# An attention and feed-forward layer whose four compute engines each get an explicit order of work

### What does this kernel compute?

```python
x = x + _layernorm(_L0_attn_ref(_layernorm(x), Wq, bq, Wk, bk, Wv, bv, Wo, bo))
x = x + _layernorm(_L0_ffn_ref(_layernorm(x), gate_W, gate_b, wi_W, wi_b, wo_W, wo_b, lora_A, lora_B))
...
q, k = (rope(q), rope(k))
att = jnp.einsum('bhqd,bhkd->bhqk', q, k) / scale
att = jax.nn.softmax(jnp.where(mask, att, -jnp.inf), axis=-1)
y = jnp.einsum('bhqk,bhkd->bhqd', att, v)
return y.transpose(0, 2, 1, 3).reshape(b, t, N_EMBD) @ Wo.T + bo
...
top1 = jnp.argmax(jax.nn.softmax(logits, axis=-1), axis=-1)
base = jnp.einsum('bsd,fd->bsf', x, wi_W) + wi_b
for i in range(lora_A.shape[0]):
    lora = jnp.einsum('bsr,fr->bsf', jnp.einsum('bsd,rd->bsr', x, lora_A[i]), lora_B[i])
    inter = jax.nn.relu(base + lora)
    out = out + (top1 == i)[..., None] * (jnp.einsum('bsf,df->bsd', inter, wo_W) + wo_b)
```

### Which lines change?

The common table of slots is replaced by one string of letters for each engine, and go_through walks it. "S" is one buffer of scores, "X" one exponential, "M" one mask, "N" one layer-norm load, "W" one step of matmuls on constants during the first piece. In TensorE's string the two "S" of a round mostly stand side by side, and the "V" of round r mostly follows the scores of round r + 1; before it followed those of round r + 2. Values and scores are computed by the same instructions. The transposes "T" of pieces 1 and 2 use both bench banks in turn, and some waits are adapted to that. The layer-norm loads, formerly part of "F", are stages of their own. The steps on constants between the head and the first test become part of "W".

```diff
-NF, NG, NTS, NE = 4, 6, 4, 14
+NTS = 4
...
-HEAD = "01010GGGGGTTGTT"
-EARLY = ["xy10aGbG", "xyaGbV1G", "xyabV", "xyTTTTVGGBab",
-         "xyabVF", "xyaFbV", "xyaFbVF", "xyabVGG", "xyabVGG", "xyaTbVT", "xyaTbVT", "xyVGGBab"]
...
-    plan = EARLY + ["xyabV"] * (NR - len(EARLY))
-    for p in range(3, NP):
-        plan[ROUND0[p] - 2] += "B"
-    for p, lo in ((3, 12), (4, 23), (5, 40), (6, 60), (7, 84)):
-        spread(plan, "FFFFGGGGTTTTGG", lo, ROUND0[p] - 2)
-    spread(plan, "E" * 72, 12, ROUND0[7])
-    spread(plan, "E" * 26, ROUND0[7], NR)
...
+ORDER = {
+    "PE":
+        "01001WW1WWWWTTTTWWWBSSSSVSSVTTSSVTVTBSSFSFSVFSSVSSVSTSTVSTSVSTSFVSSBFSSVFVSSVSSVSTSVSTSVTSSVTESS"
...
+        "SVSSEVESSVSSVESSVESSVESSVESSVESSVSESVSSVESSVSESVSSVSSVSSVESSVESSVSSVESSVESSVESSVESSVESSVSSVSSVV",
+    "DVE":
+        "NN010N01G01GF1NGGGGTGBGGGGVGTVTBFFGGFFGGGGVTTFBFGGFVFGGGGTTEFVFLEGEGGBGGVGFETFETETEETEFEVEEFEGEG"
...
+    "ACT":
+        "GGGTTTXXGGXXXGXTXXTXXXXXGGXXGXXTXXTXXXXXXXGGXXXGXXTXXXTXXXXXXXXXXXXXXGXXXXXXXXXXXXXXXXXXXXXXXXXX"
...
+    "POOL":
+        "NNNMMMMMMMMMMMMMMMMMMMMMMEMMMMEMMMMEMMMMEEMMMMEMMEEMMMMEMMEEMMMMEMMEEMMMMEEEMMEMMEEMMEMM",
+}
...
+        def go_through(order, chains):
+            for letter in order:
+                next(chains[letter])
+            for stages in chains.values():
+                assert next(stages, "end") == "end"
...
-            return (score_banks[k] if i == 0 else bench[1 if i < SPLIT else 0][:, :]).bitcast(BF16)
+            return (score_banks[k] if i == 0 else bench[1 - k % 2 if i < SPLIT else 0][:, :]).bitcast(BF16)
...
-            for r in ROUNDS:
-                for letter in SLOTS[r.n]:
-                    if letter in "ab":
-                        scores_of(ROUNDS[r.n + 1], "ab".index(letter))
-                    elif letter == "V" and r.n:
-                        values(ROUNDS[r.n - 1])
-                    elif letter == "B":
-                        begin_piece(r.p + 1)
-                    elif letter in lanes:
-                        next(lanes[letter])
-            values(ROUNDS[-1])
+            go_through(ORDER["PE"], {"0": f_pe(0), "1": f_pe(1), "F": chain(f_pe, 2, NP), "T": chain(t_pe, 0, NP),
+                                     "E": chain(e_pe, 0, NP - 1), "S": all_scores(), "V": all_values(), "B": tests(),
+                                     "W": warm_head()})
```

More of the change, by code:

```diff
@@ L94 @@
 BW = BF + D
-NF, NG, NTS, NE = 4, 6, 4, 14
+NTS = 4
 ASSIST = 4
 SPLIT = 3
-HEAD = "01010GGGGGTTGTT"
-EARLY = ["xy10aGbG", "xyaGbV1G", "xyabV", "xyTTTTVGGBab",
-         "xyabVF", "xyaFbV", "xyaFbVF", "xyabVGG", "xyabVGG", "xyaTbVT", "xyaTbVT", "xyVGGBab"]
[L112 to L118, removed]
-    plan = EARLY + ["xyabV"] * (NR - len(EARLY))
-    for p in range(3, NP):
-        plan[ROUND0[p] - 2] += "B"
-    for p, lo in ((3, 12), (4, 23), (5, 40), (6, 60), (7, 84)):
-        spread(plan, "FFFFGGGGTTTTGG", lo, ROUND0[p] - 2)
-    spread(plan, "E" * 72, 12, ROUND0[7])
-    spread(plan, "E" * 26, ROUND0[7], NR)
[L126 to L131, removed]
+ORDER = {
+    "PE":
+        "01001WW1WWWWTTTTWWWBSSSSVSSVTTSSVTVTBSSFSFSVFSSVSSVSTSTVSTSVSTSFVSSBFSSVFVSSVSSVSTSVSTSVTSSVTESS"
+        "FVFSSVEFSSVSESVSSVSSBVSSVSSVSSVSSVTSSVSTSVETSESTVSSVESSFESSVESSVESSVVSESVFSSVEFSSVSESBVSSVESSVSS"
+        "VSSVSSTVSSTVSTSVSSVETSESVFSSVESSFESSVVESSVFESSVESSVTSSEVSSVSSVETSSVTSSBTVSSVEFSSVSFSVSSVFSSEVESS"
+        "VSSVSESVSSVESSVESSVESSVTSSEVSSVTSSVETSSVTSSVESSVSSEVSSVSSVSSVESSVESSBVSSVSESVSESVSSVSESVSSVESSVS"
+        "SEVSSVSSVESSVSSVESSVSSVESSVSSVSSVSSEVESSVSSVESSVSESVSSVSESVSSVSESVSSVSESBSSVVESSVSESVSSVESSVSSVS"
+        "SVSSEVESSVSSVESSVESSVESSVESSVESSVSESVSSVESSVSESVSSVSSVSSVESSVESSVSSVESSVESSVESSVESSVESSVSSVSSVV",
+    "DVE":
+        "NN010N01G01GF1NGGGGTGBGGGGVGTVTBFFGGFFGGGGVTTFBFGGFVFGGGGTTEFVFLEGEGGBGGVGFETFETETEETEFEVEEFEGEG"
+        "EBGGVGGFETFTETEETEEFEFGEVGGEGFGEGEETFETTBTVEFEFGEGEGEEGEFGEGETEVETETTEEEEEEBEVEEEEEEEEVEEEEEEEEE"
+        "BEVEEEEEEEEEEEEEEVEEEEEEEEEEEEV",
+    "ACT":
+        "GGGTTTXXGGXXXGXTXXTXXXXXGGXXGXXTXXTXXXXXXXGGXXXGXXTXXXTXXXXXXXXXXXXXXGXXXXXXXXXXXXXXXXXXXXXXXXXX"
+        "XXXXXXGXXXXXXXXXXXXXXXXXXXXXXXXGXXXXXXXXXXXXXXXXXXXXXXXXXXGXXXXXXXXXXXXXXXXXXXXXXXXXXXXXXXXXXXXX"
+        "XXXXXXXXXXXXXXXXXXXXXXXXXXXXXXXXXXXXXXXXXXXXXXXXXXXXXXXXXXXXXXXXXXXXXXXXXXXXXXXXXXXXXXXXXXXXXXXX"
+        "XXXXXXXXXXXXXXXXXXXXXXXXX",
+    "POOL":
+        "NNNMMMMMMMMMMMMMMMMMMMMMMEMMMMEMMMMEMMMMEEMMMMEMMEEMMMMEMMEEMMMMEMMEEMMMMEEEMMEMMEEMMEMM",
+}
 def layer(nc, x, wqkv, wo, bias, gate_a, wi, wi_b, lora_b, wo_ff, cos, sin, out):
@@ L329, in g_act @@
             act = nc.scalar
-            yield
             act.wait_ge(gd.sem, gd.at(i, "qk"))
@@ L346, in g_act @@
                     act.copy(*copy_of(i, name)).then_inc(copies_act.sem, 1)
-            yield
-            if i < ASSIST:
+                yield
                 act.wait_ge(gd.sem, gd.at(i, "part2"))
@@ L361, in t_act, with exponentials @@
                     act.copy(turned_to(i, k), turned_at(i, k).rearrange("p (a t) -> p a t", t=P)).then_inc(out_act, 1)
-                yield
+                    yield
         @block.scalar
         def _(act):
[L366 to L376, removed]
-                    next(lanes[letter])
-            for r in ROUNDS:
-                for letter in SLOTS[r.n]:
-                    if letter in "xy":
-                        exponential(r, "xy".index(letter))
-                    elif letter in lanes:
-                        next(lanes[letter])
+            def exponentials():
+                for n in range(2 * NR):
+                    used = 2 * ROUNDS[n // 2].width(n % 2)
+                    act.wait_ge(scores_ready, n + 1)
+                    if n >= NB:
+                        act.wait_ge(probs_used, (n - NB) // 2 + 1)
+                    act.activation(probs[n % NB][:, :, 0:used], scores[n % RING][:, :, 0:used], ACT.Exp, scale=SCALE)\
+                       .then_inc(probs_ready, 1)
+                    yield
+            go_through(ORDER["ACT"], {"X": exponentials(), "G": chain(g_act, 0, NP), "T": chain(t_act, 0, NP)})
             act.wait_ge(tp.sem, tp.at(0, "hTa"))
@@ L395, in f_pe @@
             m, xn, xnT = bench[1 if i == 1 else 0], xn_[:, i % 2, :, :], xnT_[:, i % 2, :]
[L398 to L401, removed]
+            if i == 2:
+                pe.wait_ge(fd[0].sem, fd[0].at(0, "v"))
+            if i > 1:
                 wait_rows(pe, i - 1, 3)
@@ L426, in t_pe @@
             for k in range(NTS):
-                if i == 0:
-                    pass
-                elif k:
+                if 0 < i < SPLIT and k >= 2:
+                    wait_rows(pe, i, k - 2)
+                elif i >= SPLIT and k:
                     wait_rows(pe, i, k - 1)
-                elif 1 < i < SPLIT:
-                    wait_rows(pe, i - 1, 3)
-                else:
+                elif i == 1:
+                    pe.wait_ge(fd[1 - k].sem, fd[1 - k].at(0, "v"))
+                elif i:
+                    if i == 2 and k == 0:
+                        wait_rows(pe, 1, 2)
                     pe.wait_ge(fd[i % 2].sem, fd[i % 2].at(i // 2, "v"))
@@ L452, in e_pe @@
                 pe.wait_ge(w2_in, 8 * 16)
-                wait_rows(pe, SPLIT - 1, 3)
+                wait_rows(pe, SPLIT - 1, 2)
             else:
@@ L522, in warm_head @@
         def warm_head():
[L524 to L527, removed]
+            for name in "rc rs qk prod rest part2 kmax c0 red".split():
+                nc.tensor.wait_ge(gd.sem, gd.at(0, name))
+                warm(4, mixed[0])
                 yield
-            yield
-            yield
         def tail_pe():
@@ L638, in begin_piece @@
                     pe.sem_inc(rm_pe, RMP0[p + 1] - RMP0[p])
[L640 to L663, removed]
+            def all_scores():
+                for n in range(2 * NR):
+                    r, j = ROUNDS[n // 2], n % 2
+                    w, kt, q = r.width(j), r.kts[j], r.q0 * P + r.q_from[j]
+                    if n >= RING:
+                        pe.wait_ge(probs_ready, n - RING + 1)
+                    for bank, col, hd in r.places(j):
+                        lo, pair = HR * (hd % 2), (GH * r.g + hd) // 2
+                        mm = pe.matmul(scores[n % RING][:, bank, col:col + w],
+                                       ka[lo:lo + HR, pair, kt * P:(kt + 1) * P],
+                                       qa[lo:lo + HR, pair, q:q + w], start=True, stop=True)
+                    mm.then_inc(scores_ready, 1)
+                    yield
@@ new lines, in all_values @@
+            def all_values():
+                for r in ROUNDS:
+                    pe.wait_ge(probs_ready, 2 * r.n + 2)
+                    if r.last:
+                        pe.wait_ge(masked, MASKED[r.n])
+                    if r.begins and r.p:
+                        pe.wait_ge(mixed_out, 2 * (r.p - 1) + r.bank + 1)
+                    for j in range(2):
```

(99 more changed lines are left out.)

### What did one profiled run look like?

The page is one execution under the profiler, slowest core; times in us unless marked ns, Lnnn a source line. Parts: engine busy times, 40 slices in busy tenths (PEclk is TensorE's granted clock), DMA queues, the critical chain, the costliest instruction groups (busy, mean ns, idle before and its releaser), DMA issues.

```text
span 468.7 us, 10386 instructions
## 1 busy us (share of the span) xinstructions
PE 367.9 (78%) x4315; PEld 188.6 (40%) x4315; DVE 222.0 (47%) x780; ACT 285.5 (61%) x329; POOL 68.3 (15%) x115
## 2 busy tenths in 40 slices
PE   6854476486737986898967989889799899999885
PEld 4622122142314543344423544444345444434453
DVE  5764233436282467336553365524744443243254
ACT  1471355437633676658854788768696897898500
POOL 5040111112110122011210112101201111111110
PEclk9855576678875999899987999999899999999979
DMA  7000000000000000000000000000000000000000
GB/s 212 3 2 0 1 1 2 0 2 2 1 1 1 1 13 2 2 1 1 13 3 1 2 14 1 2 1 13 2 2 3 13 1 1 14 2 1 1 12 13
DMA packets 4262, 4.30 MB, mean 9 GB/s; under 512 B 784, under 2 KB 3216, under 8 KB 4208
## 3 DMA queue, kind: packets, MB, share of 16 engines
q1 hardware_dynamic: 4208, 3.55, 2.7%
HBM read 2.50 MB, written 1.05 MB: 8 GB/s over the span
## 4 chain that ended last, share of the span: by engine, by line
PE 49%; DVE 23%; issue 13%; ACT 12%; POOL 2%; DMA 1%; DVEq 0%; POOLq 0%; ACTq 0%
PE mixed L660 19%; PE scores L647 11%; ACT probs L371 10%; PE bench L441 4%; PE bench L500 3%; PE bench L509 3%; PE bench L412 2%; DVE xn L795 2%; PE bench L502 1%; DVE qa L916 1%; DVE st L1062 1%; DVE rs L837 1%; DVE qk L844 1%; DVE quarters L898 1%; POOL rstd L698 1%
## 5 line engine op out<-in xcount | busy, mean ns | idle before, releaser
L371 ACT ACTIVATE probs<-scores 128x1024 f32<-128x1024 f32 (+1 forms) x288 | 262.1, 977 | 117.1 <-PE scores L647 116.7
L660 PE MATMUL mixed<-probs,va 128*18 128x256 f32 (+1 forms) x2304 | 160.4, 401 | 0.0
L647 PE MATMUL scores<-qa,ka 64*128 64x256 bf16 (+1 forms) x1152 | 102.9, 285 | 55.4 <-ACT probs L371 36.0
L647 PEld LDWEIGHTS scores<-qa,ka 64*128 64x128 bf16 x1152 | 40.7, 97 | 116.2 <-ACT probs L371 80.0
L660 PEld LDWEIGHTS mixed<-probs,va 128*18 128x18 f32 x2304 | 56.2, 102 | 64.1 <-issue 37.2
L753 POOL TENSOR_SCALAR_AFFINE_SELECT probs<-probs 128x512 f32<-128x512 f32 x64 | 41.7, 676 | 211.5 <-ACT probs L371 211.5
L713 POOL TENSOR_TENSOR rs<-ve,half 128x2 f32<-128x2 f32 x21 | 15.3, 730 | 127.5 <-DVE ve L1067 127.5
L1123 DVE TENSOR_SCALAR hid<-bench,wib_s 128x256 f32<-128x256 f32 x28 | 12.3, 479 | 35.7 <-PE bench L502 35.7
L441 PE MATMUL bench<-ident_b,parts 128*128 128x128 bf16 x224 | 19.8, 240 | 5.9 <-ACT ka L361 3.3
L916 DVE COPY qa<-bench 128x1024 bf16<-128x1024 bf16 x14 | 9.7, 692 | 30.1 <-PE bench L441 30.1
L1209 DVE COPY oa<-mixed 128x256 f32<-128x256 f32 x16 | 6.8, 422 | 30.7 <-PE mixed L660 30.7
(11 more groups left out here) (169 smaller groups left out, 342.3 us busy)
## 6 DMA issues: line engine op xcount, KB each, us to landing
xs<-x SPq DMA_DIRECT2D x4, 256.0 KB, 5.2
y<-out_s SPq DMA_DIRECT2D x7, 128.0 KB, 1.8
bias_s<-bias SPq DMA_DIRECT2D x1, 340.0 KB, 3.8
wi_s<-wi SPq DMA_DIRECT2D x1, 256.0 KB, 5.0
wff_s<-wo_ff SPq DMA_DIRECT2D x1, 256.0 KB, 4.7
wqkv_s<-wqkv SPq DMA_DIRECT2D x1, 192.0 KB, 2.8
oa<-lora_b SPq DMA_DIRECT2D x3, 64.0 KB, 4.7
y<-out_s SPq DMA_DIRECT2D x2, 64.0 KB, 1.6
```

The lines of the kernel that those rows point to most:

```text
L371: act.activation(probs[n % NB][:, :, 0:used], scores[n % RING][:, :, 0:used], ACT.Exp, scale=SCALE)\
L647: mm = pe.matmul(scores[n % RING][:, bank, col:col + w], ka[lo:lo + HR, pair, kt * P:(kt + 1) * P], qa[lo:lo + HR, pair, q:q + w], start=T ...
L660: mm = pe.matmul(mixed[r.bank][32 * hd:32 * hd + GV, r.q_from[j]:r.q_from[j] + w], va[:, kt, r.g, hd, :], probs[n % NB][:, bank, col:col + w],
```

### How long did it take before?

| | before |
|---|---|
| median of 3 executions | 470.45 us (469.17 to 471.48) |
| profiled execution: time, span | 470.43 us, 468.7 us |
| mean granted TensorE clock | 0.876 |
| TensorE busy | 367.9 us (78%) |
| ScalarE busy | 285.5 us (61%) |
| VectorE busy | 222.0 us (47%) |
| GpSimd busy | 68.3 us (15%) |
| the 288 exponentials | 262.1 us, 117.1 us idle ahead of them |
| the 2304 matmuls with the values | 160.4 us |
| the 1152 matmuls for scores | 102.9 us |

### What happened to the run time?

The kernel now needs 16.0% less time.

The changed kernel takes 394.75 us (median of 4, 394.43 to 395.0) against 469.87 us for the kernel before on the same chip; the ratio is 0.8397, 95% interval 0.8372 to 0.8421.

The account below looks back on a forecast made before the run. The prediction saw three regimes: TensorE nearly full near 400 us, partly idle in the middle, and early stretches where order decides who waits. It summed 470.5 - 13 - 8 + 5 + 2 = 456 us, range 441 to 472.

Parts of the forecast that it names:

- near the end: Near 400 us: TensorE is busy 37.7 of 40 us, so no order can take much there.
- the early stretch: From 40 to 60 and 80 to 100 us: TensorE busy only 8.9 and 11.6 of 20 us; order decides who waits.
- the early pieces: Piece 1 and the next three: 5 us back, then two to three at each, about 13 us in all.
- the middle: Middle 160 us: auxiliary stages placed by readiness may give back a third of 25 idle us, 8 us.
- the norm load ahead of xn: VectorE's second load at 53.03 us holds up the next piece's normalising and projection; moving it gives 5 us back there.
- the low clock: From 40 to 60 and 80 to 100 us: TensorE at a half to two thirds of full clock; no saving counted.
- The masks: 32 closing rounds: values stand behind GpSimd's mask, 0.3 us a round, 10 us at worst, 5 us counted as loss.
- The head: Ahead of the first piece: statistics and normalising moved there delay its exponentials by about 2 us.
- Scores back to back: Scores side by side: save nothing by themselves, since they wait on ScalarE for the same events.
- The rival: 32 closing rounds: TensorE stalls the full 0.8 us at every mask, 26 us, giving 483 us; chance of slower 0.16.

### Why was the prediction wrong?

**The main cause.** Nearly all of the gain is the order. With the old order put back into the new code the kernel took 467.1 us; the change took 394.8 us. The traces of the two show what went: TensorE waited 36.3 us for ScalarE's exponentials, 18.4 us for the tests and 17.8 us for the normalised xn, and now waits 14.1, 4.0 and 0 us for them, and 4.9 us for masks, which is new. That is 49.5 of the 52.3 us by which its idle time fell. The largest single part is VectorE's order. With TensorE's new string, and VectorE ordered so that a stage runs as soon as it may and the six G stages of a piece run in a row, the kernel took 448.1 us, and TensorE stood 37.5 us in six waits for results of VectorE; in the longest, traced in a run with the same strings but for ScalarE's, the result lay behind such a row. VectorE's own string from the change brought it to 404.5 us, with those waits down to 0.4 us (GpSimd's string and the place of one exponential changed with it). ScalarE's string gave the last 10 us. TensorE's string is no gain by itself: with rule-made orders on the other engines the kernel took 444.3 us with the new and 443.1 us with the old. VectorE's new order with TensorE's old one was not run, so it stays open how much of the 44 us hangs on the two orders fitting each other.

**Where the engine was bound, and where it was not.** The prediction said that near the end nothing can be got, and that the early stretch is where order decides. The last piece took 68.9 us before and 71.1 us after: right. The early stretch, from the first exponential to that of piece 3, took 110.1 us and takes 69.2: right that order decides there. But pieces 3 to 6 gave as much, and the prediction had counted little on them.

**The step that failed: the size of the early and middle terms.** The prediction added up 13 us for the early pieces (5 at piece 1, two to three at each of the next three) and 8 us in the middle, "a third of 25 idle us". The stretch up to piece 3 gave 40.9 us. Pieces 3 to 6 took 238.6 us and take 198.2, so the middle gave 40.4. With 6.9 us lost ahead of the first exponential, 2.2 us in the last piece and 3.2 us won behind the last exponential that is the whole difference of the spans, 75.4 us. Two things were left out. First, only one chain was followed, the norm load ahead of xn. Moving the norm loads alone gave 13.1 us, for the most part 3.6 us in piece 1, not far from the 5 given to it, 4.6 us in pieces 2 and 3 and 6.9 us in piece 5, less 2.9 us in the head. So the 13 us match that chain in sum, which is luck, since half of it came in piece 5; and nothing was counted for the rest. The old order had the same fault at many handovers, as the waits above show. The middle lost 23 us of idle time and not a third of 25: TensorE was idle for 33.1 us between 140 and 380 us before, and for 9.9 us between 100 and 300 us after. Second, TensorE's busy time was taken as fixed, though the prediction had named the low clock. With the old order in the new code it was 365.8 us, and with the new order 345.1 us, 20.7 us less for the same instructions; the mean granted clock was 0.883 and 0.958. Two runs in between fit: 358.0 us at 0.912, with the norm loads moved in the old order, and 348.7 us at 0.949, with all of the change but ScalarE's string. From 80 to 100 us the clock went from 0.66 to 0.99. The Trainium skill ("TensorE: Matmul & The Clock Gate", What's actually happening) says that the array's clock is either 1.2 or 2.4 GHz, depending on how busy the engine has been; the trace agrees, with 0.50 granted from 40 to 60 us before and 1.00 from 100 to 372 us after. Two slips of arithmetic are small beside this: 7.3 idle of 40 us is 29 us in 160, not 25 (the trace has 23.7 us from 140 to 300 us), and the sum is 456.5 us.

**The masks: wrong in sign.** The prediction added 5 us, because the values of a round now stand behind GpSimd's mask in 32 closing rounds. TensorE does wait 4.9 us for masks, so the number came out, but by luck: it is seven waits of up to 1.1 us and not a little at each of 32 rounds. And the earlier values pay more than they cost: with the values one round later from round 24 on, the kernel took 403.4 us, 8.6 us more, and ScalarE waited 8.8 us for the value matmuls to free a probability buffer, which the prediction put at nothing. In the old order, the values one round earlier gave 6.6 us.

**The head: too small.** The statistics and normalising moved ahead of piece 0 were to delay its exponentials by 2 us. The first came at 30.5 us instead of 23.6, 6.9 us later. The norm loads moved alone in the old order made it 2.9 us later, so the term fits what it named, and the rest of the new head cost 4 us more. The trace after shows it won back inside piece 0, which takes 15.8 us instead of 25.2.

**Scores back to back.** The prediction gave nothing for this. No run tests it by itself; the old order mostly had them side by side too.

**The rival.** 26 us of full stalls at the masks did not come: the seven waits came to 4.9 us, the longest 1.1 us.

**A theory that fell afterwards.** From the two traces it looked as if early preparation were the cause, since the flags had come 1.6 to 2.1 us ahead of the piece and now come 20 to 39 us ahead. With the preparation of pieces 3 to 7 spread over earlier rounds of the old table the kernel took 471.3 us, 4 us more than the old order. Pieces 5 and 6 became shorter by 14.5 us together, and pieces 2 and 4 longer by 18.9. In the run with TensorE's new string and the other engines by rule the flags of pieces 3 to 5 came at 84.6, 108.0 and 158.3 us, near those of the changed kernel (79.8, 105.5 and 144.7), and it took 444.3 us. So early flags alone do not make the kernel fast.

### What carries over to other kernels?

With engines that work strictly in their own order, a wait on the critical engine is priced by everything behind it. The question to ask of each handover is what stands ahead of the producer's stage in the producer's own queue: long work that nobody needs soon (here ten microseconds of a later piece's preparation) must not stand there. A common table holds the producer's and the consumer's part of a stage at one place: moving the preparation earlier in it moved the waits and gained nothing. A new order on the consumer alone bought nothing either, with rule-made orders around it (the earlier values alone gave 6.6 us in the old order), so measure orders together. When idle time of TensorE goes, count its busy time as variable too; here 20.7 of the 73.0 us that the order gave were that.

### What did the runs show of the hardware?

TensorE's matmuls did not only stop during the waits but ran slower around them. A value matmul of 256 columns took 622 ns at a granted clock of 0.50 and 382 ns at 1.00, and over the kernel the value matmul averaged 401 ns in the kernel before and 376 ns in the changed one, with the same shapes; the mean granted clock was 0.876 and 0.958. Between 40 and 60 us, where TensorE was busy 8.9 of 20 us, it was granted 0.50 of its clock; busy 13.9 of 20 us in the changed kernel, 0.83. ScalarE's and VectorE's instructions did not change with the order: an exponential took 977 ns and the copy to hid 479 ns in both. The Trainium skill ("PSUM — Partial Sum Buffer", Engine vs sequencer instructions) says that the queues of ScalarE, VectorE and GpSimd are strictly first in, first out; the run in which VectorE had six G stages ahead of the copies to hid agrees: the copies had their input at 186.22 us and started at 195.48, behind those stages, and TensorE waited 7.99 us for 0.85 us of copies.
